# A two-layer block on one core: the second layer's weight rounding moved between engines in block 0, and a new order of a recurrent step's products

### Which function is being tuned?

```python
# layer 0: a top-k mask per batch row, then an MX-quantized gated FFN, added to x
x = x + ffn0(topk_mask(fside * cond * softmax(x) / 16, k=2560), w0_gate, w0_up, w0_down)
# layer 1: a GRU over 256 time steps (4 batch rows, width 256) ...
def cell(h, x):
    gi = x @ W_ih + b_ih;  gh = h @ W_hh + b_hh
    r = sigmoid(i_r + h_r);  z = sigmoid(i_z + h_z)
    n = tanh(i_n + r * h_n)
    return (1 - z) * n + z * h
# ... then a ternary-weight gated FFN with 8-bit activations, added to x
weight_quant(w) = clip(round(w * s), -1, 1) / s,  s = 1 / max(mean|w|, 1e-5)
x = x + ffn1(gru(cond, x), w1_gate, w1_up, w1_down, ln_weight)
```

### What does the change do?

Before, ScalarE scaled a chunk of weights and added the magic number, VectorE took it off and clipped at 1 into one of two buffers, TensorE transposed the chunk's four parts in one step, and VectorE moved them out of PSUM with the clip at -1. After it, GpSimd scales and adds the magic number, ScalarE takes it off into one of eight buffers, which lie in tiles that are no longer in use, TensorE's transposes follow a table of their own, and VectorE clips at both ends as it moves a chunk out. Two transposed chunks share a PSUM bank. The last mask transposes move to the last two steps. Apart from this, in every step of every block the r gate's low products (`whi`, low part) stand behind three of the n gate's four `wlo` products, and the fourth behind them.

```diff
+W1_BUF = 8
...
         wsum = sb("wsum", [P, 3], F32)
         wmean = sb("wmean", [P, 3], F32)
         wsc = sb("wsc", [P, 3], F32)
-        w1m = sb("w1m", [P, 512], F32)
-        w1q = sb("w1q", [P, 2, 512], BF16)
+        w1m = sb("w1m", [P, 2, 512], F32)
+        nmagic = sb("nmagic", [P, 1], F32)
+        w1q = [t[:, 512 * n:512 * n + 512] for t in (khi[:, :, :].rearrange("p b r -> p (b r)").bitcast(BF16), wabs) for n in range(4)]
         w1gT = wq[0][:, :].rearrange("p (c i) -> p c i", c=KC)
         w1uT = wq[1][:, :].rearrange("p (c i) -> p c i", c=KC)
         w1dT = wq[2][:, :].rearrange("p (c i) -> p c i", c=IC)
...
         def quarter(t, q):
             return t[:, 256 * q:256 * q + 256]
 
-        W1_STEP = [9, 10, 11, 12, 13, 16, 17, 18, 19, 20, 22, 24]
-        w1_bank = [(psA_bank if c < 5 else psB_bank)[c % 2] for c in range(12)]
+        W1_PE = {7: (0, 6), 8: (6, 12), 9: (12, 18), 10: (18, 24), 11: (24, 30), 12: (30, 32), 30: (44, 48)}
+        W1_PE.update({u: (14 + u, 15 + u) for u in range(18, 30)})
+        W1_ACT = {2: 0, 3: 1, 4: 2, 6: 3, 7: 4, 8: 5, 9: 6, 10: 7, 16: 8, 17: 9, 18: 10, 19: 11}
+        W1_DVE = {20: 0, 21: 1, 22: 2, 25: 3, 26: 4, 27: 5, 28: 6, 29: 7, 43: 8, 51: 9, 59: 10, 61: 11}
+        w1_bank = [psB_bank[0]] * 2 + [psB_bank[1]] * 2 + [psA_bank[0]] * 2 + [psA_bank[1]] * 2 + [psB_bank[1]] * 2 + [psB_bank[0]] * 2
 
         mask_bank = [[pk[0], pk[2]], [psB_bank[1], psB_bank[1]]]
 
...
                 pool.wait_ge(hu_ok, blk * 4 + 2 * (half + 1))
                 nc.gpsimd.tensor_tensor(hv[:, sl], hg[:, sl], lnw[:, sl], ALU.mult).then_inc(hv_ok, 1)
 
+            def w1_round(c):
+                if not c:
+                    pool.wait_ge(wsc_ok, 1)
+                if c > 1:
+                    pool.wait_ge(w1q_ok, c - 1)
+                nc.gpsimd.tensor_scalar(w1m[:, c % 2], w1[c // 4][:, 512 * (c % 4):512 * (c % 4) + 512], wsc[:, c // 4:c // 4 + 1], MAGIC,
+                                        ALU.mult, ALU.add).then_inc(w1m_ok, 1)
+
             def pool_block(blk, ffn0, ffn1):
 
                 tile, done = blk + 1, blk - 1
...
                     nc.gpsimd.tensor_tensor(c_gu[:, :], c_g[:, :], c_u[:, :], ALU.mult).then_inc(fcoef_ok, 1)
                     pool.wait_ge(fcoef_ok, done * 8 + 3)
                     nc.gpsimd.tensor_tensor(c_gu2[:, :], c_gu[:, :], c_gu[:, :], ALU.mult).then_inc(fcoef_ok, 1)
+                else:
+                    for c in range(8):
+                        w1_round(c)
                 if ffn0:
                     ffn0_scale(tile)
                     ffn0_dequant(tile, 0)
                     ffn0_dequant(tile, 1)
+                if not ffn1:
+                    for c in range(8, 12):
+                        w1_round(c)
                 if not ffn1:
                     return
                 ln_weight(done, 0)
...
 
             def act_w1(u):
 
-                if u in W1_STEP:
-                    c = W1_STEP.index(u)
-                    act.wait_ge(wsc_ok, 1)
-                    wait(act, w1q_ok, c)
-                    nc.scalar.activation(w1m[:, :], w1[c // 4][:, 512 * (c % 4):512 * (c % 4) + 512], ACT.Identity,
-                                         bias=magic[:, :], scale=wsc[:, c // 4:c // 4 + 1]).then_inc(w1m_ok, 1)
+                if u in W1_ACT:
+                    c = W1_ACT[u]
+                    act.wait_ge(w1m_ok, c + 1)
+                    if c >= W1_BUF:
+                        act.wait_ge(w1t_ps, c - W1_BUF + 1)
+                    nc.scalar.activation(w1q[c % W1_BUF], w1m[:, c % 2], ACT.Identity, bias=nmagic[:, :]).then_inc(w1q_ok, 1)
 
             def act_step(t, par, u):
                 act.wait_ge(r_ps, t + 1)
...
                 if u in (13, 14):
                     if u == 13:
                         pe.wait_ge(iq_ok, tile * 2 + 1)
+                    if tile == 1:
+                        pe.wait_ge(w1t_ok, 2 if u == 13 else 4)
                     for c in range(2) if u == 13 else range(2, 8):
                         if c == 4:
                             pe.wait_ge(iq_ok, tile * 2 + 2)
...
                         if j == 0:
                             pe.wait_ge(x1_ok, nblk + 1)
                             if nblk == 1:
-                                pe.wait_ge(w1t_ok, 5)
+                                pe.wait_ge(w1t_ok, 8)
                         if j < 2 and nblk > 1:
                             pe.wait_ge(hg_ok if j else hu_ok, nblk * 4 - 4)
                         if not nblk:
...
                         mm.then_inc(y_ps, 1)
 
             def pe_w1(u):
-                if u - 2 in W1_STEP:
-                    c = W1_STEP.index(u - 2)
-                    pe.wait_ge(w1q_ok, c + 1)
-                    for i in range(4):
-                        src = wchunk_src(w1q[:, c % 2, :], c // 4, 0, i)
-                        mm = nc.tensor.transpose(w1_bank[c][:, 64 * i:64 * i + 64].bitcast(BF16), src, identb[:, :])
-                    mm.then_inc(w1t_ps, 1)
-                if u >= STEPS - B:
-                    if u == STEPS - B:
-                        pe.wait_ge(w1t_ok, 12)
-                    mask_transpose(1, u - (STEPS - B))
-
+                for i in range(*W1_PE.get(u, (0, 0))):
+                    c = i // 4
+                    if i % 4 == 0:
+                        pe.wait_ge(w1q_ok, c + 1)
+                        if c == 4:
+                            pe.wait_ge(inter_ok, 8)
+                        if c in (9, 11):
+                            pe.wait_ge(w1t_ok, c)
+                        if c in (8, 10):
+                            pe.wait_ge(iqT_ok, 4)
+                        if c == 10:
+                            pe.wait_ge(x1_ok, 2)
+                    src = wchunk_src(w1q[c % W1_BUF], c // 4, 0, i % 4)
+                    mm = nc.tensor.transpose(w1_bank[c][:, 256 * (c % 2) + 64 * (i % 4):256 * (c % 2) + 64 * (i % 4) + 64].bitcast(BF16),
+                                             src, identb[:, :])
+                    if i % 4 == 3:
+                        mm.then_inc(w1t_ps, 1)
+                if u == STEPS - 2:
+                    pe.wait_ge(w1t_ok, 10)
+                    mask_transpose(1, 0)
+                if u == STEPS - 1:
+                    for b in range(1, B):
+                        mask_transpose(1, b)
 
             n_out4, z_out4 = ([t[:, odd[a]].rearrange("p (c b s) -> p c b s", c=KC, s=3) for a in range(2)] for t in (ps_n, ps_z))
 
...
                 nc.tensor.matmul(bank[:, 0:6 * GC], selT[:, 0, NBLK, :], onesb[:, 0:6 * GC],
                                  start=True, stop=False, skip_group_check=True).then_inc(acc_ok, 1)
 
-            def product(gate, w, part, hp, at, odd_t, last=None):
+            def product(gate, w, part, hp, at, odd_t, last=None, some=range(4)):
 
                 for c in range(KC):
                     for k in range(KC):
+                        if KC * c + k not in some:
+                            continue
                         lhsT = w[:, k, gate * H + c * P:gate * H + (c + 1) * P]
                         if part == "both":
                             rhs = hp[:, :, k * B:(k + 1) * B, 2].rearrange("p a b -> p b a")
...
                 product(0, wlo, 0, hp, at, odd_t)
                 product(0, whi, 0, hp, at, odd_t)
                 pe.wait_ge(ncopy_ok, t + 1)
-                product(2, wlo, 0, hp, at, odd_t)
+                product(2, wlo, 0, hp, at, odd_t, some=range(0, 3))
                 pe.wait_ge(hlo_ok, t + 1)
                 product(0, whi, 1, hp, at, odd_t, r_ps)
+                product(2, wlo, 0, hp, at, odd_t, some=range(3, 4))
                 product(2, whi, "both", hp, at, odd_t, n_ps)
                 if not t:
                     pe.wait_ge(zfirst_ok, 1)
...
 
             def dve_w1(u, mid):
 
-                if mid and u - 1 in W1_STEP:
-                    c = W1_STEP.index(u - 1)
-                    dve.wait_ge(w1m_ok, c + 1)
-                    if c >= 2:
-                        dve.wait_ge(w1t_ps, c - 1)
-                    v.tensor_scalar(w1q[:, c % 2, :], w1m[:, :], -MAGIC, 1.0, ALU.add, ALU.min).then_inc(w1q_ok, 1)
-                if not mid and u - 2 in W1_STEP:
-                    c = W1_STEP.index(u - 2)
+                if 2 * u + (not mid) in W1_DVE:
+                    c = W1_DVE[2 * u + (not mid)]
                     dve.wait_ge(w1t_ps, c + 1)
-                    v.tensor_scalar(wchunk_dst(w1T[c // 4], c // 4, c % 4), w1_bank[c][:, 0:256].bitcast(BF16)
-                                    .rearrange("p (a b) -> p a b", a=(2 if c < 8 else 4)), -1.0, None, ALU.max).then_inc(w1t_ok, 1)
+                    v.tensor_scalar(wchunk_dst(w1T[c // 4], c // 4, c % 4), w1_bank[c][:, 256 * (c % 2):256 * (c % 2) + 256].bitcast(BF16)
+                                    .rearrange("p (a b) -> p a b", a=(2 if c < 8 else 4)), -1.0, 1.0, ALU.max, ALU.min).then_inc(w1t_ok, 1)
 
             def dve_ffn(u, mid, blk, dpar):
 
```

(5 more changed lines are left out.)

### What does the profiler show before the change?

The page is one execution under the profiler, slowest core; times in us unless marked ns, Lnnn a source line. Parts: engine busy times, 40 slices in busy tenths (PEclk is TensorE's granted clock), DMA queues, the critical chain, the costliest instruction groups (busy, mean ns, idle before and its releaser), DMA issues.

```text
span 571.9 us, 24045 instructions
## 1 busy us (share of the span) xinstructions
PE 457.0 (80%) x9749; PEld 370.9 (65%) x9749; DVE 438.9 (77%) x2325; ACT 300.2 (52%) x1325; POOL 88.3 (15%) x190
## 2 busy tenths in 40 slices
PE   4002766645879999999999999999999999978764
PEld 3001554435679877977887787788779778866642
DVE  6999998898887688668758856875886697567655
ACT  4198976672456455545544554454455445434524
POOL 1430000010030006003300600230051014001101
PEclk9999995565755555555555555555555555555555
DMA  8315000000000000000000000000000000000000
GB/s 301 141 47 174 3 2 2 1 1 1 3 3 3 3 3 5 2 13 3 4 3 13 3 4 11 4 3 3 12 4 3 13 3 5 2 13 2 3 12 9
DMA packets 8183, 12.03 MB, mean 21 GB/s; under 512 B 748, under 2 KB 6920, under 8 KB 8072
## 3 DMA queue, kind: packets, MB, share of 16 engines
q1 hardware_dynamic: 7920, 10.42, 5.4%
q10 hardware_dynamic: 152, 0.08, 0.0%
HBM read 9.45 MB, written 1.05 MB: 18 GB/s over the span
## 4 chain that ended last, share of the span: by engine, by line
PE 65%; DVE 20%; ACT 8%; issue 5%; DMA 1%; SPq 0%; POOL 0%; POOLq 0%; DVEq 0%; ACTq 0%
PE pk L988 36%; PE psA L890 8%; PE psA L829 7%; PE psA L757 4%; DVE pk L1477 3%; ACT rrow L654 3%; DVE hpart L1482 3%; ACT cnt_sb L540 2%; PE psB L761 2%; PE psB L864 2%; ACT zrow L656 1%; ACT wq L531 1%; PE psB L855 1%; PE psB L947 1%; DVE mxa L1144 1%
## 5 line engine op out<-in xcount | busy, mean ns | idle before, releaser
L988 PE MATMUL pk<-hpart,whi 128*128 128x4 f16 (+1 forms) x5120 | 227.1, 168 | 0.0
L988 PE MATMUL pk<-hpart,wlo 128*128 128x4 f16 x3072 | 187.6, 169 | 23.2 <-DVE hpart L1482 19.6
L988 PEld LDWEIGHTS pk<-hpart,wlo 128*128 128x128 f16 x3072 | 143.5, 105 | 86.7 <-DVE hpart L1482 84.7
L988 PEld LDWEIGHTS pk<-hpart,whi 128*128 128x128 f16 x5120 | 195.6, 103 | 0.0
L654 ACT ACTIVATE rrow<-pk 128x8 f32<-128x8 f32 x256 | 46.3, 181 | 132.0 <-PE pk L988 130.4
L1477 DVE TENSOR_TENSOR_SCAN pk<-rrow,pk 128x24 f32<-128x24 f32 x256 | 53.9, 211 | 72.2 <-ACT rrow L654 60.6
L656 ACT ACTIVATE zrow<-pk 128x16 f32<-128x16 f32 x256 | 49.3, 192 | 72.8 <-DVE pk L1477 72.8
L1482 DVE TENSOR_TENSOR_SCAN hpart<-zrow,pk 128x24 f16<-128x24 f32 x256 | 52.0, 203 | 27.5 <-ACT zrow L656 27.0
L890 PE MATMUL psA<-x1buf,wih 128*128 128x128 f32 x184 | 63.8, 456 | 0.5 <-DVE x1buf L1519 0.5
L757 PE MATMUL psA<-onesb,hit 128*128 128x1 bf16 x512 | 30.1, 169 | 41.0 <-DVE hit L1190 40.9
L660 ACT COPY pk<-gin 128x48 f32<-128x48 f32 x255 | 54.8, 215 | 0.0
(11 more groups left out here) (295 smaller groups left out, 754.7 us busy)
## 6 DMA issues: line engine op xcount, KB each, us to landing
w_g<-in_L_ffn_w_gate_dram SPq DMA_DIRECT2D x2, 1024.0 KB, 6.3
w_u<-in_L_ffn_w_up_dram SPq DMA_DIRECT2D x2, 1024.0 KB, 7.4
w_d<-in_L_ffn_w_down_dram SPq DMA_DIRECT2D x2, 1024.0 KB, 8.0
xs<-in_x_dram SPq DMA_DIRECT2D x4, 256.0 KB, 3.8
out_dram<-res SPq DMA_DIRECT2D x30, 32.0 KB, 1.6
whh<-in_L_cond_W_hh_dram SPq DMA_DIRECT2D x1, 768.0 KB, 10.2
wih<-in_L_cond_W_ih_dram SPq DMA_DIRECT2D x1, 768.0 KB, 10.9
lnw<-in_L_ffn_ln_weight_dram SPq DMA_DIRECT2D x1, 512.0 KB, 11.6
```

Source lines behind the costliest of these rows:

```text
L988: mm = nc.tensor.matmul(o, lhsT, rhs, start=False, stop=(last is not None and k == KC - 1), skip_group_check=True)
```

### How long did it take before?

| what | value |
|---|---|
| time, median of 3 (range) | 573.69 us (573.69 to 574.01) |
| profiled execution: its own time / its span | 573.6 us / 571.9 us |
| busy share: TensorE, weight load, VectorE, ScalarE, GpSimd | 80%, 65%, 77%, 52%, 15% |
| the chain that ended last, by engine | TensorE 65%, VectorE 20%, ScalarE 8%, issue 5% |
| granted TensorE clock from 150 us on | 0.50 |
| r sigmoid (L654): idle before it, waiting for TensorE | 130.4 us over 234 of 256 |
| first n scan (L1477) of block 0 | 144.2 us |
| cast of a finished block's states (L1393), first and last of 8 | 199.3 and 553.2 us |

### What was expected?

The recurrence (r, scan, z, scan, about 1.57 us a step) was taken to set the time. 573.7 less 2.5 for the product order and net 2.3 in block 0 gave 568.9 us, range 565.3 to 572.3.

### What happened to the run time?

The kernel now needs 1.3% less time.

The changed kernel took 567.29 us, median of 4 runs (567.27 to 567.45); the kernel before took 573.85 us beside it (573.69 to 575.27). The ratio is 0.9874, with a 95% interval of 0.986 to 0.9889. The profiled execution's span is 565.5 us, 6.4 less than before.

A forecast was written before the change was run, and what follows sets the result against it.

The forecast's parts named there:

- both mechanisms: Every step: r's low products start earlier, about 2.5 us; block 0: fewer transpose delays and no VectorE casts, net about 2.3 us.
- The order: Every step: r's low products start 0.01 us earlier, held by the state's low part; about 2.5 us over 256 steps.
- Four transposes behind two projection products: Block 0, seven steps: four transposes hold TensorE past the new state; one a step fits, saving about 2.3 us.
- VectorE's twelve casts: Block 0: VectorE loses twelve 0.41 us casts, a few stretched to 1.23 us; perhaps 1.2 us was on the chain.
- Six transposes at once and the crowded last two steps: Block 0: six transposes at once in u = 7 to 11 and the crowded last two steps may cost 1.2 us.
- the danger named as the way to slower: GpSimd's twelve sums stretch VectorE's work 0.8 us each, half on the chain; about 576 us; chance of slower 0.09.

### Why the prediction came out as it did

The forecast was 568.9 us (565.3 to 572.3); 567.29 was measured. Direction and both mechanisms were right. The sizes of two terms were off, by about 1 us each, and 0.9 us of the gain was not forecast.

The main cause of the outcome is block 0, which fell from 55.0 to 50.4 us: VectorE no longer casts the weights there, two of its casts having been held up while GpSimd ran, and no step has four weight transposes behind other fillers on TensorE any more. With block 0's rearrangement alone the kernel's ratio was 0.991, or 5.2 us; with the new order of the products alone it was 0.9965, or 2.0 us.

*The order was to give 0.01 us a step, 2.5 us in all, and not a whole product pair's 0.027, because r's low products would then wait for the low part of the state.* Right: they started 0.31 us after a step's first weight load where they had started after 0.32, and the order alone measured 2.0 us (1.2 to 2.8), 0.008 a step. With one pair more moved behind them they still started at 0.31.

*Four transposes behind two projection products cost 0.33 us in seven steps, and single ones fit: 2.3 us.* Right: those seven steps fell from 1.89 to 1.57 us, 2.24 together, and putting twelve transposes back in fours raised exactly the three steps that got them, by 0.33 each. A single one cost 0.013 us.

*VectorE's twelve casts, a few of them stretched while GpSimd was busy, were to give 1.2 us.* This term was mis-sized: steps 11 to 15 of block 0, where the stretched casts lie, gave 2.35 us. The stretching itself is 1.43 of it. VectorE's second scan stands behind the cast; it started 1.27 us (step 11) and 1.10 us (step 13) after the first scan instead of 0.47, and steps 10 and 14, with an unstretched cast, kept the 0.47. The long casts ended 0.28 us after the GpSimd operation in which they had started. With two sums put in PSUM, or with GpSimd's operations cut in quarters, they took 0.48 to 0.68 us and no longer 1.23 and 1.06, and their steps lost 0.92 to 0.95 us with GpSimd still busy. On the same point the Trainium skill, "SBUF — State Buffer", section "SBUF: two separate sides", states that the port pair which VectorE and GpSimd share is an "exclusive lock, not a bandwidth split", which the one that starts first keeps for the whole instruction; the trace agrees with its 0.28 us behind the end.

The prediction stopped at the stretched casts and did not read their neighbours, where the trace shows the other 0.9 us, most of it in two steps. In step 12 the place between the two scans held a cast of layer 0 as well as one of weights, and the second scan came 0.77 us after the first (0.30 more than usual). Step 14 had four weight transposes behind six of layer 0's, and TensorE took up the new state 0.28 us after the scan that made it instead of 0.05; it took 0.35 us more than an ordinary step. So the cost of four weight transposes was counted in seven steps and stood in others too. Steps 12 and 14 before (timeline of the kernel before):

```profile
163.93 0.20 DVE L1477 TENSOR_TENSOR_SCAN pk<-rrow,pk 128x24 f32<-128x24 f32 x1
164.04 0.41 DVE L1358 TENSOR_SCALAR yc<-y 128x512 bf16<-128x512 fp8e4 x1
...
164.37 0.41 DVE L1381 TENSOR_SCALAR w1q<-w1m 128x512 bf16<-128x512 f32 x1
...
164.70 0.19 DVE L1482 TENSOR_TENSOR_SCAN hpart<-zrow,pk 128x24 f16<-128x24 f32 x1
...
167.99 0.56 PEld L855 LDWEIGHTS psB<-identb,iq 128*128 128x128 bf16 x6
...
168.45 0.20 DVE L1482 TENSOR_TENSOR_SCAN hpart<-zrow,pk 128x24 f16<-128x24 f32 x1
...
168.50 0.47 PEld L957 LDWEIGHTS psA<-identb,w1q 128*128 128x128 bf16 x4
...
168.93 0.31 PEld L988 LDWEIGHTS pk<-hpart,wlo 128*128 128x128 f16 x4
```

*Six transposes at once and the crowded last two steps were to return 1.2 us.* This term was mis-sized too. They returned nothing: steps 7 to 11, with six each, took 1.56 us apart from one of 1.64, and the last two took 1.56. Steps 28 and 29, which lost their mask transposes to them, even gave 0.21. What came back was 0.21 us in steps 4 and 9, and it came from the danger named as the way to slower: a selection on VectorE beside one of GpSimd's sums took 0.61 us for two operations instead of 0.47, and a small operation on exponents 0.31 instead of 0.17. That danger stayed small: ten of the twelve sums take only 0.69 us, and most of VectorE's larger operations beside them have an input in PSUM, though that this spared them was not tried.

So block 0 was forecast as 2.3 + 1.2 - 1.2 = 2.3 us and was 2.24 + 2.35 + 0.21 - 0.21 = 4.6 us.

One part was not forecast at all. Six steps of the later blocks took 0.2 to 0.4 us more than their neighbours in the trace before, three in the trace after, worth 1.9 and 0.9 us. The places belong to the program: the kernels with the old block 0 showed the same six, those with the new one the same three. About 0.9 us of the 2.4 us that the later blocks lost is therefore not the order of the products. Block 0's 4.4 us and these 0.9 make up the 5.2 us of the rearrangement alone: the six blocks behind block 0 took 303.9 us in its trace, against 304.8 in the two kernels with the old block 0 and the old order that were measured beside it. (The trace before, taken at another time, has 303.9 too; its ordinary steps took 1.567 us where those of the other three took 1.574.) What VectorE waits for in these steps was not tried and stays open; the last section says what stands beside them in the traces.

### What carries over to other kernels?

Read the length of each step from its repeated marker, before and after; a block's excess over the ordinary steps says at once how much a rearrangement can give, where a list of stretched instructions counts only a part. Before moving work past a wait, find which of two inputs of the next operation comes last and by how much: three products ahead of the wait gained 2.0 us, two gave back more than that, because the other input became the last. Filler on an engine in the loop costs little until it outlasts the gap, so put it where the gap is free: six transposes in a step with no other filler on TensorE cost nothing, four behind two projection products 0.33 us.

### What did the runs show of the hardware that was not expected?

- The margin at r's low products is tiny. Moving a second pair of 0.027 us behind the wait made n's last product start 0.024 us later and the scan 0.021 us later, so in the changed kernel n's products arrive only some 0.003 us ahead of being last (an estimate from the two differences).
- VectorE's cast and GpSimd's operation hold each other up. Cut to 128x128, GpSimd's operations took 0.40 us, but up to 0.58 when they started during a cast of VectorE between two SBUF tiles; such casts in turn ended 0.28 us after the GpSimd operation in which they started.
- GpSimd pays for each instruction: its eight operations of 128x128 took 3.27 us where two of 128x512 took 2.05. Of the 1.22 us, two waits for a cast are 0.36; the rest is an estimated 0.14 us for each of the six extra ones (undisturbed short ones follow each other every 0.36 us, long ones every 1.01).
- In the six long steps of the trace before, one of VectorE's scans starts late though its releaser is done; here the sigmoid ends at 222.80 and the scan starts at 223.15 (timeline of the kernel before, and its DMA queues from 223.8 to 223.9 us: packets, MB, share):

```profile
222.62 0.18 ACT L654 ACTIVATE rrow<-pk 128x8 f32<-128x8 f32 x1 [0.31 <-PE pk L988]
...
223.15 0.21 DVE L1477 TENSOR_TENSOR_SCAN pk<-rrow,pk 128x24 f32<-128x24 f32 x1 [0.45 <-ACT rrow L654]
...
q14 instruction: 1, 0.01, 29.6%
```

In all eight traces, each of these late scans is followed 0.3 to 0.9 us after its start by a transfer of 8 KB on this queue, which carries instructions and has only 24 or 25 such transfers in the 370 us from the second block on. That VectorE waits there for its instructions is likely, but no run showed it.
